# A four-layer graph network: the two rows of node scores made by turning a repeated column

## The chip, the cores and the metric

One core of a Trainium2 chip runs the whole program. The metric is the device time of one execution in microseconds, as a median of several.

## The reference, cut to what matters

There are 16 graphs of 512 nodes with 256 features. Each graph passes through four layers, each of them `x = x + layer(relu(layernorm(x)), adj)`. Two of them weigh the adjacency by a score of the pair of nodes:

```
layer 0:  Xw = h @ Wv + bv;  sj = Xw @ aw[:256];  si = Xw @ aw[256:]
          e = leaky_relu(sj[j] + si[i] + ab);  alpha = adj * exp(e), rows divided by their sum
          H = sum over k of Xk @ Wk[k] + bk[k], with Xk multiplied by alpha from one k to the next
layer 1:  s = (h @ w) @ a;  A = tanh((s[i] + s[j]) / 8) * 8, leaky, exp, times adj, rows normalised
          out = A @ h @ w, times the row sum of adj
layer 2:  attention with 8 heads of 32 features, scores times 2 * adj, softmax
layer 3:  neighbours' mean, concatenated with x, times W, relu
```

The pair scores need one node's score as a column (one value per partition) and the other node's as a **row** of 512 values that stands in every partition. The change is in how these two rows, of si in layer 0 and of s in layer 1, are made.

## The kernel before, in words

Nodes lie in 4 blocks of 128 partitions, features in 2 blocks. Every engine goes once through one list, SEQUENCE, and issues its own parts of it in that order. The list comes from ORDER (from line 35), a list of words `name:index:lag` written out by hand: one pass of it, a step, works on graph t - lag of each word, so that layer 0 of one graph, attention of the graph before it and layer 3 of one still older are interleaved. Nothing overtakes anything on an engine: a part that waits holds up all parts behind it on its engine. Each part counts up a semaphore of its name, and readers wait for it.

PSUM has 8 banks, handed out in turn by hand_out_banks (line 146) to the TensorE parts in their order. A part takes a bank only when the reader of what lay there eight banks earlier is done; a score part takes four banks at once.

TensorE's parts that matter here (lines 343 to 513):

- `product3` (line 357) makes a product of features and weights as three products of rounded fp32r halves (high times high, high times low, low times high), each over 2 feature blocks, so six matmuls. `g_ab` (layer 0, 512 columns), `g_c` (layer 0, 256 columns of values, one of sj and one column of zero weights), `y` (layer 1, 256 columns, one of s, one of zeros), and qk, v, z use it.
- `si` (line 410) and `s1` (line 431) are product3 with a weight block whose 128 columns are all the same (`w_si`, `w_s1`), against all 512 nodes. So the row comes out in all 128 partitions, by six matmuls of 512 columns.
- `turn` transposes one 128x512 tile of attention probabilities by four 128x128 transposes (line 467), `score` makes four heads' 128x512 scores (line 460), `weight` multiplies probabilities with values, `out2` (line 489) waits for `ctx`, the copy of what weight left. `hop1`, `hop2`, `agg1` and `adj3` are aggregations over nodes (line 385): four products for each of four blocks. The first block of agg1 waits, product by product, for alpha1:0 to alpha1:3.

ScalarE copies the row out of PSUM into `row` (`si_copy` line 550, `s1_copy` line 575). In layer 0, `e_pre` (line 562) then makes leaky_relu(row + sj) for each block. In layer 1, `y_copy` (lines 570, 571) copies the column of s, times 0.125, to `s8` and the values to `gg`; `t_tanh` (line 580) reads row and s8, VectorE's `t_max` (line 783) is the leaky part, `t_exp` (line 584) the exponential, and VectorE's `alpha1` (line 787) the product with adj. ScalarE also does the `exp` of attention (line 596) and `p_copy` (line 608), which copies each turned tile out.

VectorE's `g_bias` (lines 747, 748) reads the column of sj and the values of g_c out of PSUM; `mask` (line 826) multiplies scores with adj and takes the row's peak, 16 to 32 of them a graph; `inverse` (line 831) follows each exp. GpSimd's `negate` follows each mask, its `scale` each inverse, and turn waits for scale.

Where the two rows stand in ORDER before:

```
... turn:5:2 si:0:1 negate:10:2 g_c:1:1 ... g_bias:1:1 p_copy:5:2 exp:8:2 si_copy:0:1 score:3:2 ...
... low1:1:2 s1:0:2 s1_copy:0:2 deg:0:1 y:0:2 y:1:2 y_copy:0:2 t_tanh:0:2 y:2:2 y:3:2 adj3:0:3 ...
```

Of the kernel before, what the change touches and what calls it, by code (L numbers as in the profile page):

```python
# [5 lines left out]
F32 = mybir.dt.float32  # L6
F32R = mybir.dt.float32r
# [37 lines left out]
    z_copy:1:3 z:3:3 high1:1:2 z_copy:2:3 z_copy:3:3 low1:1:2 s1:0:2 s1_copy:0:2 deg:0:1 y:0:2 y:1:2 y_copy:0:2  # L45
    t_tanh:0:2 y:2:2 y:3:2 adj3:0:3 t_max:0:2 deg:1:1 y_copy:1:2 y_copy:2:2 t_tanh:1:2 y_copy:3:2 t_exp:0:2
# [20 lines left out]
    scale:11:2 exp:12:2 g_bias:3:1 e_pre:2:1 negate:14:2 inverse:12:2 g_ab:0:1 score:4:2 p_copy:8:2 e_pre:3:1
    mask:16:2 turn:9:2 g_copy:0:1 turn:10:2 mask:17:2 g_ab:1:1 negate:15:2 turn:11:2 negate:16:2 x_bias:1:2
    p_copy:9:2 exp:13:2 mask:18:2 inverse:13:2 exp:14:2 weight:0:2 inverse:14:2 p_copy:10:2
    p_copy:11:2 exp:15:2 mask:19:2 scale:12:2 scale:13:2 scale:14:2 turn:12:2 turn:13:2  # L70
    turn:14:2 p_copy:12:2 g_ab:2:1 inverse:15:2 negate:17:2 e_exp:0:1 ctx:0:2 scale:15:2 g_copy:1:1
    score:5:2 turn:15:2 p_copy:13:2 alpha0:0:1 e_exp:1:1 exp:16:2 p_copy:14:2 mask:20:2 p_copy:15:2 x_bias:2:2
    e_exp:2:1 e_exp:3:1 inverse:16:2 g_ab:3:1 weight:1:2 alpha0:1:1 g_copy:2:1 mask:21:2 negate:18:2 mask:22:2
    exp:17:2 negate:19:2 mask:23:2 g_copy:3:1 alpha0:2:1 scale:16:2 alpha0:3:1 inverse:17:2 turn:16:2 exp:18:2
    negate:20:2 score:6:2 scale:17:2 hop1:0:1 negate:21:2 exp:19:2 exp:20:2 negate:22:2 inverse:18:2 scale:18:2
    turn:17:2 inverse:19:2 sum1:0:1 negate:23:2 mask:24:2 inverse:20:2 ctx:1:2 scale:19:2 turn:18:2 negate:24:2
    p_copy:16:2 exp:21:2 p_copy:17:2 mask:25:2 inverse:21:2 scale:20:2 hop1:1:1 x_bias:3:2 exp:22:2 negate:25:2
    inv1:0:1 sum1:1:1 exp:23:2 hop1:2:1 mask:26:2 mix1:0:1 inverse:22:2 inv1:1:1 sum1:2:1 negate:26:2
    inverse:23:2 mix1:1:1 exp:24:2 inv1:2:1 turn:19:2 mask:27:2 scale:21:2 hop1:3:1 negate:27:2 p_copy:18:2
    mix1:2:1 sum1:3:1 scale:22:2 exp:25:2 p_copy:19:2 inv1:3:1 turn:20:2 mix1:3:1 p_copy:20:2 turn:21:2  # L80
    p_copy:21:2 inverse:24:2 scale:23:2 exp:26:2 inverse:25:2 exp:27:2 score:7:2 scale:24:2 mask:28:2
# [80 lines left out]
def gnn_program(nc, x_in, adj_in, Wv0, bv0, aw0, ab0, Wk0, bk0, w1, a1, Wq, bq, Wk, bk, Wv, bv, Wo, bo, W3, out):  # L162
    with ExitStack() as ctx:
        def sb(name, shape, dt=F32):
            return ctx.enter_context(nc.sbuf_tensor(name, shape, dt))
# [41 lines left out]
        sj = sb("sj", [P, NT])  # L207
        s8 = sb("s8", [P, NT])
# [10 lines left out]
        w_si = [sb(f"w_si{i}", [P, DC, P], F32R) for i in range(2)]  # L219
        w_s1 = [sb(f"w_s1{i}", [P, DC, P], F32R) for i in range(2)]  # L220
# [122 lines left out]
        def _(pe):  # L343
# [44 lines left out]

            for part in SEQUENCE:
# [127 lines left out]
        def _(act):  # L517
            for part in SEQUENCE:
                name, i, g = part
                par = g % 2  # L520
                if name in ("high0", "high1", "high2", "high3"):
                    layer = int(name[-1])
                    if i == 0:
                        if layer == 0:
# [51 lines left out]
                elif name == "t_tanh":  # L576
# [3 lines left out]
                    act.activation(alpha[:, i, :], row, ACT.Tanh, scale=0.125, bias=s8[:, i:i + 1])\  # L580
# [88 lines left out]
        def _(dve):  # L669
# [18 lines left out]
            def split_blocks(weight, n):  # L688
                for c in range(DC):
                    dve.tensor_scalar(weight[0][:, c, :], one_block, col[:, n, c:c + 1], None, ALU.mult)\  # L690
                        .then_inc(s_prep, mark())
                dve.wait_ge(s_prep, prepared[0])
                for c in range(DC):
                    dve.scalar_tensor_tensor(out=weight[1][:, c, :], in0=one_block, scalar=col[:, n, c:c + 1],
                                             in1=weight[0][:, c, :].bitcast(F32), op0=ALU.mult, op1=ALU.subtract)\
                        .then_inc(s_prep, mark())

            for part in SEQUENCE:
# [41 lines left out]
                elif name == "g_bias":  # L740
                    if i == 0:
                        dve.wait_ge(done["x1"], at("x1", NT - 1, g - 1))
                        dve.wait_ge(done["e_pre"], at("e_pre", NT - 1, g - 1))
# [112 lines left out]
                elif name == "weights0":  # L856
# [17 lines left out]
                    for c in range(DC):  # L874
                        for n, lo in ((1, 0), (2, D), (0, 2 * D)):
                            pairs.append((wg, (c, lo, D), raw_k0[:, n, c, :]))
                        pairs.append((wg, (c, 3 * D, 1), col[:, 0, c:c + 1]))
                    split_columns(pairs, "g")
                    split_blocks(w_si, 1)
                    dve.wait_ge(s_prep, prepared[0])  # L880
                    dve.memset(dmax[:, 0:1], 0.0).then_inc(done["weights0"], 1)  # L881
                elif name == "weights1":
# [7 lines left out]
                    split_blocks(w_s1, 2)  # L890
# [46 lines left out]
```

## Time and profile before

| | |
|---|---|
| median of 3 runs | 1647.44 us (1647.42 to 1647.61) |
| the profiled execution's own time | 1649.34 us |
| its span, first to last instruction | 1647.5 us |
| TensorE busy | 1576.8 us, 96% |
| VectorE, ScalarE, GpSimd busy | 69%, 62%, 43% |
| mean granted TensorE clock | 0.995 of full |

PE is TensorE's matmuls and PEld its weight loads, which run beside them. Matmuls are pipelined, so their busy time and their single durations say more than they cost: what a group costs is read from its start to the start of the next group. Times in the rows are from the start of the span. One step of the list takes some 99 us; the rows below are from the steps in the middle or near the end of the program.

### The profile page before, as it was taken

The numbers are of one execution on the slowest core, as the hardware profiler recorded it, in microseconds if no ns is written. First come the engines' busy times: TensorE is split into PE (matmuls) and PEld (weight loads), VectorE is DVE, ScalarE is ACT, GpSimd is POOL, SyncE is SP. The second block draws the span as 40 slices with busy tenths as digits, with TensorE's granted clock in tenths as the row PEclk, the third lists the DMA queues.
The fourth block names the chain that finished last, engine by engine and source line by source line (L and its number), as shares of the span: only waits on it lengthen the run. The fifth ranks groups of instructions, "written<-read, shape, count | busy, mean of one in ns | idle before, by whom it ended". The sixth has DMA issues, their size and how long they took to land.

```text
span 1647.5 us, 31562 instructions
## 1 busy us (share of the span) xinstructions
PE 1576.8 (96%) x10716; PEld 1230.8 (75%) x10716; DVE 1132.5 (69%) x3659; ACT 1023.7 (62%) x2381; POOL 701.9 (43%) x1607
## 2 busy tenths in 40 slices
PE   4799999999999999999999999999999999999987
PEld 3677878777787877878777787877878777787855
DVE  5576857768586676857768586676857768586663
ACT  2276593856748476593856748476583856648473
POOL 0055352544525355352544525355352534525362
PEclk9899999999999999999999999999999999999999
DMA  4000010000000000010000000000010000000000
GB/s 159 1 14 27 14 40 14 14 27 27 27 13 14 26 27 26 14 40 14 14 27 26 27 14 14 27 27 27 14 39 14 14 27 26 27 14 14 1 14 13
DMA packets 30190, 39.51 MB, mean 24 GB/s; under 512 B 2000, under 2 KB 21456, under 8 KB 30032
## 3 DMA queue, kind: packets, MB, share of 16 engines
q1 hardware_dynamic: 30032, 37.49, 6.9%
q8 instruction: 88, 1.44, 0.4%
q14 instruction: 70, 0.57, 0.1%
HBM read 29.10 MB, written 8.39 MB: 23 GB/s over the span
## 4 chain that ended last, share of the span: by engine, by line
PE 87%; DVE 5%; POOL 3%; ACT 2%; issue 2%; DMA 1%; SPq 0%; ACTq 0%; DVEq 0%; POOLq 0%
PE bank L385 27%; PE bank L365 24%; PE bank L467 14%; PE bank L478 7%; PE bank L460 6%; PE bank L489 4%; PE bank L398 3%; POOL rstd L649 2%; DVE ht L737 1%; POOL var_eps L645 1%; ACT ht L538 1%; PE bank L420 1%; DMA probs_t<-in_L_gnn_bk_dram 1%; ACT probs_t L608 0%; DVE g L775 0%
## 5 line engine op out<-in xcount | busy, mean ns | idle before, releaser
L664 POOL TENSOR_SCALAR scores<-scores,inverse 128x512 f32<-128x512 f32 x512 | 359.6, 708 | 165.6 <-DVE inverse L831 163.8
L826 DVE CUSTOM_DVE_ANT_0 scores<-bank,adj 128x512 f32<-128x512 f32 x512 | 334.1, 683 | 87.0 <-PE bank L460 85.7
L596 ACT ACTIVATE scores<-scores,minus_peak 128x512 f32<-128x512 f32 x512 | 369.4, 727 | 29.0 <-POOL minus_peak L659 28.9
L608 ACT COPY probs_t<-bank 128x512 f32<-128x512 f32 x512 | 280.4, 596 | 61.6 <-PE bank L467 61.5
L645 POOL TENSOR_SCALAR var_eps<-mean_var 128x1 f32<-128x1 f32 x256 | 67.0, 262 | 569.6 <-DVE mean_var L717 568.0
L467 PEld LDWEIGHTS bank<-ident,scores 128*128 128x128 f32 x2048 | 228.1, 140 | 93.4 <-issue 45.1
L467 PE MATMUL bank<-ident,scores 128*128 128x128 f32 x2048 | 277.5, 276 | 2.7 <-POOL scores L664 2.7
L385 PE MATMUL bank<-gg,alpha 128*128 128x257 f32 x1024 | 236.4, 383 | 3.3 <-DVE alpha L787 3.3
L385 PEld LDWEIGHTS bank<-gg,alpha 128*128 128x128 f32 x1024 | 190.8, 190 | 42.4 <-issue 16.7
L365 PE MATMUL bank<-wg,ht 128*128 128x258 f32 (+1 forms) x768 | 166.9, 354 | 13.5 <-DVE dmax L881 12.9
L538 ACT ACTIVATE ht<-bank 128x512 fp32r<-128x512 f32 x128 | 71.0, 593 | 173.5 <-PE bank L398 173.5
L659 POOL TENSOR_SCALAR minus_peak<-peak 128x1 f32<-128x1 f32 x512 | 96.9, 196 | 166.2 <-DVE peak L826 166.2
L649 POOL TENSOR_TENSOR rstd<-var_eps,minus_half 128x1 f32<-128x1 f32 x256 | 148.5, 580 | 21.3
L460 PE MATMUL bank<-k,q 32*128 32x512 f32 x1024 | 143.7, 639 | 0.8 <-ACT probs_t L608 0.8
L365 PEld LDWEIGHTS bank<-wg,ht 128*128 128x128 f32 x768 | 120.5, 192 | 27.9 <-DVE dmax L881 13.3
L556 ACT COPY adj_t<-bank 128x512 f32<-128x512 f32 x64 | 34.5, 608 | 153.2 <-PE bank L385 144.3
L478 PE MATMUL bank<-probs_t,v 128*32 128x256 f32 x2048 | 123.8, 382 | 2.2 <-ACT probs_t L608 2.2
L385 PE MATMUL bank<-u,alpha 128*128 128x256 f32 x512 | 118.7, 379 | 1.4 <-DVE g L775 1.4
L831 DVE RECIPROCAL inverse<-sums 128x1 f32<-128x1 f32 x512 | 73.3, 156 | 63.4 <-ACT scores L596 61.8
L385 PE MATMUL bank<-z,adj_t 128*128 128x256 f32 x512 | 115.6, 379 | 0.0
L737 DVE SCALAR_TENSOR_TENSOR ht<-bank,ht 128x512 fp32r<-128x512 f32 x128 | 83.8, 686 | 35.8 <-ACT ht L538 35.8
L365 PE MATMUL bank<-ht,wqkv 128*128 128x512 f32 x384 | 97.6, 403 | 10.2 <-ACT ht L538 8.5
(110 smaller groups left out, 2456.0 us busy)
## 6 DMA issues: line engine op xcount, KB each, us to landing
adj<-in_adj_dram SPq DMA_DIRECT2D x16, 1024.0 KB, 5.2
x_raw<-in_x_dram SPq DMA_DIRECT2D x16, 512.0 KB, 3.9
out_dram<-x SPq DMA_DIRECT2D x16, 512.0 KB, 2.9
probs_t<-in_L_gnn_Wk_dram SPq DMA_DIRECT2D x4, 256.0 KB, 7.0
probs_t<-in_L_gnn_Wv_dram SPq DMA_DIRECT2D x2, 256.0 KB, 6.5
probs_t<-in_L_gnn_W_dram SPq DMA_DIRECT2D x1, 512.0 KB, 6.0
probs_t<-in_L_gnn_bk_dram SPq DMA_DIRECT2D x3, 128.0 KB, 7.5
probs_t<-in_L_gnn_aw_dram SPq DMA_DIRECT2D x1, 256.0 KB, 6.9
```

Of the source, the lines that this page charges most:

```text
L365: last = pe.matmul(to, left(a, c), right(b, c), start=(n == 0 and c == 0), stop=(n == 2 and c == DC - 1))
L385: last = pe.matmul(to, weights[:, j, i * P:(i + 1) * P], values[:, j, :], start=(j == 0), stop=(j == NT - 1))
L460: last = pe.matmul(to[head][:, :], q[par][mine, c, r * P:(r + 1) * P], k[par][mine, c, :], start=True, stop=True)
L467: last = pe.transpose(to[:, c * P:(c + 1) * P], scores[:, i % RING, c * P:(c + 1) * P], ident[:, :])
L478: last = pe.matmul(to[head * HD:(head + 1) * HD, 0:2 * P], v[par][:, c, lo:lo + HD], probs_t[:, i % 2, head, c, :], start=(c == 0), stop=( ...
L596: act.activation(scores[:, s, :], scores[:, s, :], ACT.Exp, bias=minus_peak[:, s:s + 1], accum_out=sums[:, s:s + 1]).then_inc(done["exp"], 1)
L608: act.copy(probs_t[:, unit % 2, head, :, half * P:(half + 1) * P], bank[b][:, :].rearrange("p (c n) -> p c n", n=P)).then_inc(done["p_copy ...
L649: pool.tensor_tensor(rstd[layer][:, i:i + 1], var_eps[:, layer, i:i + 1], minus_half[:, :], ALU.pow)\
L659: pool.tensor_scalar(minus_peak[:, s:s + 1], peak[:, s:s + 1], -1.0, 0.0, ALU.mult, ALU.add)\
L664: pool.tensor_scalar(scores[:, s, :], scores[:, s, :], inverse[:, s:s + 1], 0.0, ALU.mult, ALU.add)\
L737: dve.scalar_tensor_tensor(out=ht[layer][1][:, i, :], in0=bank[b][:, :], scalar=0.0, in1=ht[layer][0][:, i, :].bitcast(F32), op0=ALU.max, ...
L826: dve.tensor_tensor_reduce(scores[:, s, :], bank[b][:, :], adj[par][:, r, :], MASK_SCALE, LOWEST, ALU.mult, ALU.max, peak[:, s:s + 1]).the ...
```

## The change

The column that was zero weights in g_c now holds the si weights, so that g_c gives si as a column too, and `g_bias` copies it to `s_i`. For layer 1 the column s8 is there already. A row is then made from a column by four transposes, each of one block's column repeated 128 times by a step of zero. The si row needs all four g_bias, the s row all four y_copy, so both parts move later in ORDER. The repeated weight blocks, their preparation, and two waits of ScalarE fall away. Tanh reads a row that is already times 0.125.

```diff
@@ ORDER, layer 1 @@
-    z_copy:1:3 z:3:3 high1:1:2 z_copy:2:3 z_copy:3:3 low1:1:2 s1:0:2 s1_copy:0:2 deg:0:1 y:0:2 y:1:2 y_copy:0:2
-    t_tanh:0:2 y:2:2 y:3:2 adj3:0:3 t_max:0:2 deg:1:1 y_copy:1:2 y_copy:2:2 t_tanh:1:2 y_copy:3:2 t_exp:0:2
+    z_copy:1:3 z:3:3 high1:1:2 z_copy:2:3 z_copy:3:3 low1:1:2 deg:0:1 y:0:2 y:1:2 y_copy:0:2 y:2:2 y:3:2 deg:1:1
+    y_copy:1:2 y_copy:2:2 y_copy:3:2 s1:0:2 adj3:0:3 s1_copy:0:2 t_tanh:0:2 t_tanh:1:2 t_max:0:2 t_exp:0:2
@@ ORDER, layer 0 @@
-    turn:5:2 si:0:1 negate:10:2 g_c:1:1 x3:3:3 g_bias:1:1 p_copy:5:2 exp:8:2 si_copy:0:1 score:3:2 store:0:3
-    inverse:7:2 mask:12:2 inverse:8:2 exp:9:2 e_pre:0:1 e_pre:1:1 scale:6:2 inverse:9:2 mask:13:2 turn:6:2
+    turn:5:2 negate:10:2 g_c:1:1 x3:3:3 g_bias:1:1 p_copy:5:2 exp:8:2 score:3:2 store:0:3 inverse:7:2 mask:12:2
+    inverse:8:2 exp:9:2 scale:6:2 inverse:9:2 mask:13:2 turn:6:2 negate:11:2 exp:10:2 scale:7:2 exp:11:2 g_c:2:1
+    scale:8:2 g_bias:2:1 scale:9:2 negate:12:2 turn:7:2 mask:14:2 inverse:10:2 scale:10:2 mask:15:2 p_copy:6:2
+    inverse:11:2 negate:13:2 p_copy:7:2 g_c:3:1 turn:8:2 scale:11:2 exp:12:2 g_bias:3:1 si:0:1 si_copy:0:1
+    e_pre:0:1 e_pre:1:1 e_pre:2:1 negate:14:2 inverse:12:2 g_ab:0:1 score:4:2 p_copy:8:2 e_pre:3:1 mask:16:2
+    turn:9:2 g_copy:0:1 turn:10:2 mask:17:2 g_ab:1:1 negate:15:2 turn:11:2 ...
...
+            def row_of(part, columns_of):
+                name, _, g = part
+                to = take(part)[0]
+                for i in range(NT):
+                    last = pe.transpose(to[:, i * P:(i + 1) * P], columns_of[:, i:i + 1].to_broadcast([P, P]), ident[:, :])
+                last.then_inc(done[name], 1)
...
                 elif name == "si":
-                    product3(take(part)[0][:, :], columns(w_si, 0, P), all_nodes(0), "right", g, 0, True)\
-                        .then_inc(done["si"], 1)
+                    pe.wait_ge(done["g_bias"], at("g_bias", NT - 1, g))
+                    row_of(part, s_i)
...
                 elif name == "s1":
-                    product3(take(part)[0][:, :], columns(w_s1, 0, P), all_nodes(1), "right", g, 1, True)\
-                        .then_inc(done["s1"], 1)
+                    pe.wait_ge(done["y_copy"], at("y_copy", NT - 1, g))
+                    row_of(part, s8)
...
-                            act.wait_ge(done["s1"], at("s1", 0, g))
...
-                            act.wait_ge(done["si"], at("si", 0, g + 2 - 1))
...
-                    act.activation(alpha[:, i, :], row, ACT.Tanh, scale=0.125, bias=s8[:, i:i + 1])\
+                    act.activation(alpha[:, i, :], row, ACT.Tanh, bias=s8[:, i:i + 1])\
...
                 elif name == "g_bias": (for i == 0)
+                        dve.wait_ge(done["si"], at("si", 0, g - 1))
...
                     dve.tensor_scalar(sj[:, i:i + 1], s_col, e_const[:, 0:1], None, ALU.add)
+                    dve.tensor_copy(s_i[:, i:i + 1], bank[b][:, D + 1:D + 2])
...
-                        dve.memset(wg[a][:, :, WG - 1:WG].bitcast(F32), 0.0).then_inc(s_prep, mark())
+                        pairs.append((wg, (c, 3 * D + 1, 1), col[:, 1, c:c + 1]))
-                    split_blocks(w_si, 1)
...
-                    split_blocks(w_s1, 2)
```

## Rows read from the trace of the kernel before

**Rows 1.** The page, busy time (share of the span) and instructions of each engine.

```profile
PE 1576.8 (96%) x10716; PEld 1230.8 (75%) x10716; DVE 1132.5 (69%) x3659; ACT 1023.7 (62%) x2381; POOL 701.9 (43%) x1607
```

**Rows 2.** The timeline, weight loads around si; columns: start, us, engine, line, operation.

```profile
1290.95 1.24 PEld L365 LDWEIGHTS bank<-ht,w_si 128*128 128x128 f32 x6
1292.23 0.91 PEld L365 LDWEIGHTS bank<-wg,ht 128*128 128x128 f32 x6
...
1296.63 0.47 PEld L467 LDWEIGHTS bank<-ident,scores 128*128 128x128 f32 x4
1297.07 1.25 PEld L365 LDWEIGHTS bank<-wg,ht 128*128 128x128 f32 x6
...
1299.75 0.85 PEld L467 LDWEIGHTS bank<-ident,scores 128*128 128x128 f32 x8 [0.76 <-ACT probs_t L608]
```

**Rows 3.** The timeline, weight loads around s1.

```profile
1351.61 1.35 PEld L365 LDWEIGHTS bank<-ht,w_s 128*128 128x128 f32 x6
1353.01 3.08 PEld L365 LDWEIGHTS bank<-wy,ht 128*128 128x128 f32 x24
1356.02 5.06 PEld L385 LDWEIGHTS bank<-z,adj_t 128*128 128x128 f32 x24
```

**Rows 4.** The timeline around ctx, where TensorE waits for a short copy.

```profile
1336.38 0.37 ACT L615 COPY ctx_n<-bank 128x256 f32<-128x256 f32 x1 [2.75 <-PE bank L478]
...
1336.90 1.97 PE L489 MATMUL bank<-wo_t,ctx_n 128*128 128x256 f32 x8 [0.64 <-ACT ctx_n L615]
```

**Rows 5.** The timeline, ScalarE and VectorE from s1_copy to alpha1:3.

```profile
1353.44 0.59 ACT L575 COPY u<-bank 128x512 f32<-128x512 f32 x1 [0.81 <-PE bank L365]
1354.16 0.17 ACT L570 ACTIVATE s<-bank 128x1 f32<-128x1 f32 x1
1354.23 0.37 ACT L571 COPY gg<-bank 128x256 f32<-128x256 f32 x1
1354.69 0.72 ACT L580 ACTIVATE alpha<-u,s 128x512 f32<-128x512 f32 x1
...
1355.45 0.69 DVE L783 SCALAR_TENSOR_TENSOR alpha<-alpha 128x512 f32<-128x512 f32 x1 [3.23 <-ACT alpha L580]
...
1356.87 0.68 ACT L584 ACTIVATE alpha<-alpha 128x512 f32<-128x512 f32 x1
...
1359.40 1.89 DVE L787 TENSOR_TENSOR alpha<-alpha,adj_t 128x512 f32<-128x512 f32 x3
```

**Rows 6.** The timeline, VectorE from mask:11 to g_bias:3, with score:3 on TensorE.

```profile
1291.78 0.69 DVE L826 CUSTOM_DVE_ANT_0 scores<-bank,adj 128x512 f32<-128x512 f32 x1
...
1293.28 1.14 PE L460 MATMUL bank<-k,q 32*128 32x512 f32 x8
...
1294.60 0.69 DVE L826 CUSTOM_DVE_ANT_0 scores<-bank,adj 128x512 f32<-128x512 f32 x1 [0.59 <-PE bank L460]
...
1297.76 0.20 DVE L747 TENSOR_SCALAR sj<-bank,e_const 128x1 f32<-128x1 f32 x1
...
1297.88 0.41 DVE L748 TENSOR_TENSOR g<-bank,bias 128x256 f32<-128x256 f32 x1
```

**Rows 7.** The timeline, ScalarE's e_pre:0 and 1, and p_copy:8.

```profile
1293.92 1.32 ACT L562 ACTIVATE alpha<-u,sj 128x512 f32<-128x512 f32 x2
...
1298.83 0.58 ACT L608 COPY probs_t<-bank 128x512 f32<-128x512 f32 x1
```

**Rows 8.** The timeline, preparation of the repeated block w_si on VectorE.

```profile
24.91 0.48 DVE L690 TENSOR_SCALAR w_si<-z,col 128x128 fp32r<-128x128 f32 x2
```

**Rows 9.** Windows; columns: stretch, length, busy of five engines, PEclk (granted), DMA share, GB/s.

```profile
1289.70:1290.95 1.25, 1.25 (x16) 1.25 (x12) 1.01 (x3) 0.93 (x4) 0.40 (x3) 1.00 0.00 0
...
1627.70:1632.00 4.30, 4.30 (x10) 3.43 (x11) 0.69 (x2) 0.58 (x1) 0.00 (x0) 0.50 0.00 0
```

**Rows 10.** The timeline, TensorE after the last graph's attention.

```profile
1625.05 0.44 PE L398 MATMUL bank<-ident,z 128*128 128x128 f32 x2 [2.44 <-DVE z L731]
...
1627.70 8.55 PE L365 MATMUL bank<-w3t,ht 128*128 128x512 f32 x24 [1.35 <-ACT ht L538]
```

More of the change, by code:

```diff
@@ L62 @@
     turn:3:2 mask:11:2 scale:5:2 exp:7:2 p_copy:3:2 negate:8:2 turn:4:2 x_bias:0:2 p_copy:4:2 negate:9:2
-    turn:5:2 si:0:1 negate:10:2 g_c:1:1 x3:3:3 g_bias:1:1 p_copy:5:2 exp:8:2 si_copy:0:1 score:3:2 store:0:3
-    inverse:7:2 mask:12:2 inverse:8:2 exp:9:2 e_pre:0:1 e_pre:1:1 scale:6:2 inverse:9:2 mask:13:2 turn:6:2
-    negate:11:2 exp:10:2 scale:7:2 exp:11:2 g_c:2:1 scale:8:2 g_bias:2:1 scale:9:2 negate:12:2 turn:7:2
-    mask:14:2 inverse:10:2 scale:10:2 mask:15:2 p_copy:6:2 inverse:11:2 negate:13:2 p_copy:7:2 g_c:3:1 turn:8:2
@@ L67 @@
[L67 to L81, printed above, removed]
@@ L82 @@
-    inverse:26:2 mask:29:2 turn:22:2 turn:23:2 negate:28:2 mask:30:2 turn:24:2 mask:31:2 exp:28:2 p_copy:22:2
-    scale:25:2 scale:26:2 inverse:27:2 negate:29:2 inverse:28:2 p_copy:23:2 exp:29:2 hop2:0:1 inverse:29:2
-    negate:30:2 turn:25:2
+    turn:5:2 negate:10:2 g_c:1:1 x3:3:3 g_bias:1:1 p_copy:5:2 exp:8:2 score:3:2 store:0:3 inverse:7:2 mask:12:2
+    inverse:8:2 exp:9:2 scale:6:2 inverse:9:2 mask:13:2 turn:6:2 negate:11:2 exp:10:2 scale:7:2 exp:11:2 g_c:2:1
+    scale:8:2 g_bias:2:1 scale:9:2 negate:12:2 turn:7:2 mask:14:2 inverse:10:2 scale:10:2 mask:15:2 p_copy:6:2
@@ new lines @@
+    inverse:11:2 negate:13:2 p_copy:7:2 g_c:3:1 turn:8:2 scale:11:2 exp:12:2 g_bias:3:1 si:0:1 si_copy:0:1
+    e_pre:0:1 e_pre:1:1 e_pre:2:1 negate:14:2 inverse:12:2 g_ab:0:1 score:4:2 p_copy:8:2 e_pre:3:1 mask:16:2
+    turn:9:2 g_copy:0:1 turn:10:2 mask:17:2 g_ab:1:1 negate:15:2 turn:11:2 negate:16:2 x_bias:1:2 p_copy:9:2
+    exp:13:2 mask:18:2 inverse:13:2 exp:14:2 weight:0:2 inverse:14:2 p_copy:10:2 p_copy:11:2 exp:15:2 mask:19:2
+    scale:12:2 scale:13:2 scale:14:2 turn:12:2 turn:13:2 turn:14:2 p_copy:12:2 g_ab:2:1 inverse:15:2 negate:17:2
@@ new lines @@
+    e_exp:0:1 ctx:0:2 scale:15:2 g_copy:1:1 score:5:2 turn:15:2 p_copy:13:2 alpha0:0:1 e_exp:1:1 exp:16:2
+    p_copy:14:2 mask:20:2 p_copy:15:2 x_bias:2:2 e_exp:2:1 e_exp:3:1 inverse:16:2 g_ab:3:1 weight:1:2 alpha0:1:1
+    g_copy:2:1 mask:21:2 negate:18:2 mask:22:2 exp:17:2 negate:19:2 mask:23:2 g_copy:3:1 alpha0:2:1 scale:16:2
+    alpha0:3:1 inverse:17:2 turn:16:2 exp:18:2 negate:20:2 score:6:2 scale:17:2 hop1:0:1 negate:21:2 exp:19:2
+    exp:20:2 negate:22:2 inverse:18:2 scale:18:2 turn:17:2 inverse:19:2 sum1:0:1 negate:23:2 mask:24:2
@@ new lines @@
+    inverse:20:2 ctx:1:2 scale:19:2 turn:18:2 negate:24:2 p_copy:16:2 exp:21:2 p_copy:17:2 mask:25:2
+    inverse:21:2 scale:20:2 hop1:1:1 x_bias:3:2 exp:22:2 negate:25:2 inv1:0:1 sum1:1:1 exp:23:2 hop1:2:1
+    mask:26:2 mix1:0:1 inverse:22:2 inv1:1:1 sum1:2:1 negate:26:2 inverse:23:2 mix1:1:1 exp:24:2 inv1:2:1
+    turn:19:2 mask:27:2 scale:21:2 hop1:3:1 negate:27:2 p_copy:18:2 mix1:2:1 sum1:3:1 scale:22:2 exp:25:2
+    p_copy:19:2 inv1:3:1 turn:20:2 mix1:3:1 p_copy:20:2 turn:21:2 p_copy:21:2 inverse:24:2 scale:23:2 exp:26:2
@@ L85 @@
+    inverse:25:2 exp:27:2 score:7:2 scale:24:2 mask:28:2 inverse:26:2 mask:29:2 turn:22:2 turn:23:2 negate:28:2
+    mask:30:2 turn:24:2 mask:31:2 exp:28:2 p_copy:22:2 scale:25:2 scale:26:2 inverse:27:2 negate:29:2
+    inverse:28:2 p_copy:23:2 exp:29:2 hop2:0:1 inverse:29:2 negate:30:2 turn:25:2
 """
@@ L207, in gnn_program @@
         sj = sb("sj", [P, NT])
+        s_i = sb("s_i", [P, NT])
         s8 = sb("s8", [P, NT])
@@ L218, in gnn_program @@
         wy = [sb(f"wy{i}", [P, DC, D + 2], F32R) for i in range(2)]
-        w_si = [sb(f"w_si{i}", [P, DC, P], F32R) for i in range(2)]
-        w_s1 = [sb(f"w_s1{i}", [P, DC, P], F32R) for i in range(2)]
         wqkv = [sb(f"wqkv{i}", [P, DC, 3 * D], F32R) for i in range(2)]
@@ L410, in _ @@
                 elif name == "si":
-                    if g == 0:
-                        pe.wait_ge(done["weights0"], 1)
-                    product3(take(part)[0][:, :], columns(w_si, 0, P), all_nodes(0), "right", g, 0, True)\
-                        .then_inc(done["si"], 1)
+                    pe.wait_ge(done["g_bias"], at("g_bias", NT - 1, g))
+                    row_of(part, s_i)
                 elif name == "turn_adj":
@@ L431, in _ @@
                 elif name == "s1":
-                    if g == 0:
-                        pe.wait_ge(done["weights1"], 1)
-                    product3(take(part)[0][:, :], columns(w_s1, 0, P), all_nodes(1), "right", g, 1, True)\
-                        .then_inc(done["s1"], 1)
+                    pe.wait_ge(done["y_copy"], at("y_copy", NT - 1, g))
+                    row_of(part, s8)
                 elif name == "agg1":
@@ L686, in split_columns @@
                                       ALU.subtract).then_inc(s_prep, mark())
[L688 to L696, printed above, removed]
             for part in SEQUENCE:
```

## The prediction

> **What bounds the kernel now.** I read the busy times first: TensorE works 96% of the span [rows 1], the next engine 69%. So the reader should expect that TensorE's time, and only that, is worth something, and that whatever makes TensorE wait is paid in full. Next I read the order of weight loads around the two products that go [rows 2, 3], because starts of successive groups give what a group really costs on TensorE. Then came the engines that would have to deliver earlier than now: ScalarE and VectorE behind s1 [rows 5], VectorE and ScalarE beside si [rows 6, 7]. Last I looked for a place where TensorE already waits for a short copy [rows 4], and at what the granted clock does after waits [rows 9, 10].
>
> **What is removed.** The s1 product holds TensorE from 1351.61 to 1353.01, 1.40 us [rows 3], the si product from 1290.95 to 1292.23, 1.28 us [rows 2]: 2.68 us a graph, 42.9 us in 16 graphs.
>
> **What is added.** Four transposes a row. A turn, also four, goes from 1296.63 to 1297.07, 0.44 us [rows 2]. Repeated columns as weights do not occur in the trace. Lower bound 0.44, since the same shape is loaded; upper bound 0.85, four times the 0.21 us that each matmul of the si product takes (1.28 over 6). I take 0.44, the row of the same operation. Two rows cost 0.88 us a graph, so without any wait the change would save 1.80 us a graph, 28.8 us. The third part is the waits.
>
> **The s row.** Now s1 stands behind all four y. Where y:3 ends, TensorE has nothing it may do until y_copy:3 is through. The nearest rows are those of ctx: a copy of 0.37 us idles TensorE 0.64 us [rows 4]. Here a multiply goes ahead of the copy and delays it by 0.07 (1354.16 to 1354.23, [rows 5]): 0.71 us, and about 0.2 us for loads that no longer run under the last matmuls; the reader of s1 started 0.43 after the following loads [rows 3, 5], which bounds that from above as nought does from below. I take 0.9 us, bounds 0.7 and 1.1. In the present order this copy ended under adj3, so nobody waited for it. Removed 1.40, added 0.44 and 0.9: almost level, 0.06 us gained.
>
> Then the chain behind the row starts later. From s1's first load it is 0.7 us to its end (0.44 of loads and the tail of the last matmul), 0.59 for s1_copy and some 0.08 for two handovers: tanh:0 starts 1.37 after it. From tanh:0 to the end of t_max:0 it is 0.76 + 0.69 = 1.45, then exp:0 0.68 with handovers of 0.04, then on VectorE, in the list's order, alpha1:0, t_max:2, t_max:3 at 0.60 each (three alpha1 in 1.89, the last of them 0.69 long), then 1.89 for alpha1:1 to 3 [rows 5]: 5.86. So alpha1:3 ends 7.23 us after s1's first load, and TensorE sees it at 7.35. TensorE gets to the fourth product of agg1:0 at 0.44 + 5.09 for adj3:0 to 2 (their loads, 5.06 long from 1356.02, [rows 3]) + 3 x 0.42 (5.09 over 12) = 6.80. It is 0.55 us short. Now alpha1:3 ends at 1361.29 [rows 5] and that product is due near 1362.4 (1356.02 + 5.09 + 1.27, [rows 3]), 1.1 us of slack, which the tanh:0 started under y has bought. Bounds nought and 1.0. The s row then costs 0.5 us net a graph (-0.06 + 0.55), bounds -0.3 and +1.1.
>
> **The si row.** Three waits.
>
> First, score:3. It is now due 1.28 earlier, at 1292.00 instead of 1293.28, but its four banks include the one that mask:11 frees; mask:11 ends at 1291.78 + 0.69 = 1292.47 [rows 6], seen at 1292.59 with the 0.12 to 0.15 that the ctx copy took to be seen [rows 4]. The si product covered this; 0.6 us comes back. Bounds 0.3 and 0.8.
>
> Second, si itself. It needs g_bias:3, and in VectorE's queue that stands behind mask:12 to 15, g_bias:2 and inverses. From score:3's start to mask:12's it is 1.32 us (1293.28, 1294.60); from mask:12 to the end of g_bias:3, 1297.88 + 0.41 = 1298.29, it is 3.69 [rows 6] with VectorE without a pause. Two copies to s_i come in on the way, at 0.12 each, what sj takes before its neighbour starts (1297.76, 1297.88). With the handover, si can start 1.32 + 3.69 + 0.24 + 0.12 = 5.37 after score:3. TensorE gets there 3.79 after it (1297.07 - 1293.28, [rows 2, 6]), as both g_c and turn:6 to 8 stay where they are. The wait is 1.58, and it doesn't depend on when score:3 starts, since the masks follow the scores. Bounds 1.2 and 1.8.
>
> Third, what is queued behind si_copy on ScalarE: e_pre:0 to 2, and only then p_copy:8, whose bank turn:10 needs. From si's first load: 0.7 to its end, 0.62 with si_copy, 0.03, three e_pre in 1.9 (0.66 each, [rows 7]), p_copy:8 0.58 [rows 7], handover 0.12: 3.95. TensorE reaches turn:10 at 0.44 + 2.68 (g_ab:0 and score:4, 1297.07 to 1299.75) + 0.44 = 3.56 [rows 2]. Wait 0.4, bounds nought and 0.9. Now e_pre:0 and 1 run at 1293.92 and p_copy:8 is through at 1299.41 [rows 7].
>
> The si row: -1.28 + 0.44 + 0.6 + 1.58 + 0.4 = **+1.74 us** a graph, bounds +0.7 and +2.7.
>
> **What costs nothing.** The copies to s_i outside that chain (0.12 each on an engine at 69%); tanh with or without its scale; the two waits that ScalarE loses, whose events come before others it keeps; VectorE's new wait for the last graph's si in g_bias:0, which is a whole step old. No DMA moves. At the start w_si is no longer built: 0.48 us for its high half [rows 8], about 0.6 for the low one, against four copies and subtractions of one column; as TensorE stands waiting for it, some 0.8 us is gained, once. In the first graph the s chain has no adj3 to run under and costs 1 to 2 us; its si has no masks ahead of it and gains 1. I let these cancel.
>
> **Sum.** 0.5 + 1.74 = 2.24 us a graph, in the 15 graphs that have a neighbour: 33.6 us. The profiled execution took 1649.34 around a span of 1647.5; this gives it 1682.9. The median of the runs is 1.9 lower, and from it, 1647.44 + 33.6 = **1681 us**, 2.0% slower. (0.2%, 3.3 us, is about what a measurement can tell from no change.)
>
> **The rivals.**
>
> - *The waits are covered* (0.13, faster). VectorE has pauses, 0.59 before mask:12 [rows 6]; if the earlier TensorE pulled all masks forward, g_bias:3 would be there in time. Then si saves 0.84, and with s1 level (0.12 by its lower terms) it is 0.96 x 16 = 15 us: 1632; with no wait at all, 1619. It decides where g_bias:3 ends against turn:8's last load. Against it: mask:12 can't precede score:3, and the distance of 3.69 is pure work.
> - *They balance* (0.07). Both rows at their lower bounds, -0.3 + 0.7, with the third wait gone and the second smaller: 1647 and a little, within 0.2%.
> - *Only si pays* (0.14, slower). The alpha chain fits under adj3: s1 gains 0.06, si costs 1.74, 1.68 x 15 = 25: 1673. For it: ScalarE's pipelining is tighter in places than I add up.
> - *ScalarE falls behind* (0.06, slower). From si_copy on it works through 2 e_pre more than before while exp:13 to 15 queue; if turn:12 and 15 also wait, 0.8 us a graph more, 12 us: 1693.
> - *The clock falls* (0.07, slower). After a wait of 2.44 us the grant was 0.50, the 1.2 GHz level [rows 9, 10], and 24 products of 512 columns took 8.55 us [rows 10] against 5.1 by the si product's 1.28 for six [rows 2]. A fall a graph behind si's wait costs about 3.4 us, 51 in all: 1732. Against: my longest wait is 1.6, and a stretch of turns alone has a grant of 1.00 [rows 9]. The Trainium skill's "TensorE: Matmul & The Clock Gate", Part 4: PE-mode transpose, says that transposes don't count as busy for the clock, which would speak for this rival, as transposes follow each wait; the trace so far doesn't agree, a stretch with twelve of them keeps the full grant.
> - That the rows are not made by transposes at all isn't a rival; the code leaves no other way.
>
> **How the numbers follow.** The forecast has 0.53 of the chance, at 1681; the terms' bounds put it between 1660 and 1695 (not all at one end). Slower is 0.53 + 0.14 + 0.06 + 0.07 = 0.80, same 0.07, faster 0.13. The range leaves out the fallen clock and the covered waits, 0.20, and holds the rest: 1646 to 1696. The cases of slower alone hold most of it.
>
> **What would show it.** In the changed profile: row groups of 128 transposes with the tiles s_i and s8, near 0.44 us from start to start; TensorE waiting 15 or 16 times for g_bias (VectorE) at the transposes, 1.2 to 1.8 us each, and 16 times for y_copy, about 0.7 idle; waits at agg1's line for alpha1, some 0.5 us a graph; scores that wait for a mask; turn waiting for p_copy; the step some 101 us in place of 99; TensorE's busy share near 92%. If the clock in the stretch behind si is below 1.00, the last rival holds. If si starts within 0.3 us of turn:8's loads, my chain on VectorE is wrong, and so is the sign.

## The result, and the profile after

The changed kernel takes **1674.32 us** (median of 4 runs, 1673.48 to 1674.74) against 1647.53 of the kernel before beside it: 1.016 times as long, 95% interval 1.0146 to 1.0175. The forecast was 1681, slower. The profiled execution took 1674.6 with a span of 1672.8.

First the busy times of the whole execution, then the waits of TensorE's matmuls from 98 to 1585 us, which leaves out the start and the tail (columns of the second: waiting line, releaser, us in total, times, longest):

```profile
PE 1561.2 (93%) x10652; PEld 1205.2 (72%) x10652; DVE 1129.0 (67%) x3717; ACT 1036.3 (62%) x2381; POOL 710.0 (42%) x1607
```

```profile
PE bank L392 <- DVE g L740: 16.8, 15, 1.1
PE bank L462 <- DVE peak L818: 10.6, 15, 1.0
PE bank L491 <- ACT ctx_n L615: 9.6, 15, 0.6
PE bank L392 <- ACT gg L571: 7.9, 15, 0.5
...
PE bank L469 <- ACT probs_t L608: 2.6, 15, 0.2
```

TensorE is busy 15.6 us less than in [rows 1], and yet the span is 25 us longer. Line 392 is the four transposes: those of s_i wait 15 times for g_bias:3, those of s8 (shown as `s`) 15 times for y_copy:3. Line 462 is score:3 waiting for mask:11, line 469 is turn:10 waiting for p_copy:8. The kernel before had none of these in its middle, only the ctx wait of the third line, and smaller ones. The table gives each wait from the modelled end of the matmul before it; measured from start to start of the weight loads, as below, the same waits are longer: 1.40 us for 1.1, and 0.79 for 0.5.

The weight loads around si in the changed kernel, to set beside [rows 2]:

```profile
1311.60 0.78 PEld L363 LDWEIGHTS bank<-wg,ht 128*128 128x128 f32 x6
1313.23 0.34 PEld L462 LDWEIGHTS bank<-k,q 32*128 32x128 f32 x8 [0.86 <-DVE peak L818]
...
1316.61 0.47 PEld L469 LDWEIGHTS bank<-ident,scores 128*128 128x128 f32 x4
1318.45 0.41 PEld L392 LDWEIGHTS bank<-ident,s_i 128*128 128x128 f32 x4 [1.37 <-DVE g L740]
1318.83 1.24 PEld L363 LDWEIGHTS bank<-wg,ht 128*128 128x128 f32 x6
1320.44 0.31 PEld L462 LDWEIGHTS bank<-k,q 32*128 32x128 f32 x8 [0.37 <-issue]
1321.51 0.42 PEld L469 LDWEIGHTS bank<-ident,scores 128*128 128x128 f32 x4 [0.76 <-issue]
1322.34 0.42 PEld L469 LDWEIGHTS bank<-ident,scores 128*128 128x128 f32 x4 [0.41 <-ACT probs_t L608]
```

Turn:8 starts at 1316.61 and needs 0.44 as in [rows 2], so si was due at 1317.05. It starts at 1318.45, 1.40 us late. Its four transposes then hold TensorE only 0.38 us, to 1318.83. Turn:10 is due 0.44 after turn:9's 1321.51 and comes at 1322.34, 0.39 late. VectorE and ScalarE in the same stretch, to set beside [rows 6, 7]:

```profile
1314.57 0.69 DVE L818 CUSTOM_DVE_ANT_0 scores<-bank,adj 128x512 f32<-128x512 f32 x1 [0.26 <-PE bank L462]
...
1317.91 0.15 DVE L739 COPY s_i<-bank 128x1 f32<-128x1 f32 x1
...
1317.98 0.42 DVE L740 TENSOR_TENSOR g<-bank,bias 128x256 f32<-128x256 f32 x1
...
1319.19 0.59 ACT L550 COPY u<-bank 128x512 f32<-128x512 f32 x1 [1.37 <-PE bank L392]
1319.86 1.95 ACT L562 ACTIVATE alpha<-u,sj 128x512 f32<-128x512 f32 x3
...
1321.72 0.56 ACT L608 COPY probs_t<-bank 128x512 f32<-128x512 f32 x1
```

From mask:12's start to the end of g_bias:3 VectorE works 3.83 us (1314.57 to 1318.40) without a pause. Then ScalarE does si_copy and three e_pre, and p_copy:8 ends at 1322.28, just before turn:10 starts. The loads around the s row, beside [rows 3]:

```profile
1373.74 3.07 PEld L363 LDWEIGHTS bank<-wy,ht 128*128 128x128 f32 x24
1377.54 0.41 PEld L392 LDWEIGHTS bank<-ident,s 128*128 128x128 f32 x4 [0.73 <-ACT gg L571]
1377.93 5.05 PEld L383 LDWEIGHTS bank<-z,adj_t 128*128 128x128 f32 x24
1383.00 0.41 PEld L383 LDWEIGHTS bank<-gg,alpha 128*128 128x128 f32 x2
1383.64 0.30 PEld L383 LDWEIGHTS bank<-gg,alpha 128*128 128x128 f32 x2 [0.23 <-issue]
1384.24 0.30 PEld L383 LDWEIGHTS bank<-gg,alpha 128*128 128x128 f32 x2 [0.31 <-issue]
1384.84 1.16 PEld L383 LDWEIGHTS bank<-gg,alpha 128*128 128x128 f32 x6 [0.30 <-issue]
```

With the 3.01 us that the y group takes in [rows 3], s1 was due at 1376.75 and is 0.79 late. Agg1:0's loads then come in pairs some 0.6 apart, one pair a product, where a product took some 0.42 before. Each pair starts some 0.1 after an alpha1 ends:

```profile
1382.84 1.89 DVE L779 TENSOR_TENSOR alpha<-alpha,adj_t 128x512 f32<-128x512 f32 x3
```

The last of these three ends at 1384.73, and the fourth product's loads start at 1384.84. The table of waits shows nothing of this, because the matmuls' modelled ends overlap; only the starts of the loads show it.

Two measures are used below: the median time, and the **step**, from one graph's first y load to the next one's (before: 1155.62 to 1254.32, 98.70 us; changed: 1173.00 to 1273.36, 100.36). 15 steps of 1.66 more are 24.9 us, of the 25.3 by which the two profiled executions differ. Within each profiled execution the steps after the first agree to 0.12 us, except that most of them have one that is some 0.35 longer; each step given below is one of those that agree.

### The profile page after: what moved, and what is told of

Same layout as the page of the kernel before. It is cut to its first block, busy times and chain, and to the rows that moved or that the text cites. A ratio compares the mean times of both kernels' runs of the same rounds, so it can differ in the third digit from the quotient of the medians.

```text
span 1672.8 us, 31492 instructions
## 1 busy us (share of the span) xinstructions
PE 1561.2 (93%) x10652; PEld 1205.2 (72%) x10652; DVE 1129.0 (67%) x3717; ACT 1036.3 (62%) x2381; POOL 710.0 (42%) x1607
## 3 DMA queue, kind: packets, MB, share of 16 engines
HBM read 29.10 MB, written 8.39 MB: 22 GB/s over the span
## 4 chain that ended last, share of the span: by engine, by line
PE 83%; DVE 7%; ACT 5%; issue 3%; DMA 1%; SPq 0%; POOL 0%; ACTq 0%; DVEq 0%; POOLq 0%
PE bank L383 27%; PE bank L363 21%; PE bank L469 11%; PE bank L462 7%; PE bank L480 7%; PE bank L491 4%; DVE scores L818 3%; PE bank L404 3%; PE bank L392 1%; ACT ht L538 1%; ACT alpha L562 1%; ACT probs_t L608 1%; PE bank L424 1%; DVE g L740 1%; ACT u L550 1%
## 5 line engine op out<-in xcount | busy, mean ns | idle before, releaser
L469 PE MATMUL bank<-ident,scores 128*128 128x128 f32 x2048 | 280.9, 276 | 5.3 <-POOL scores L664 2.7
L383 PE MATMUL bank<-gg,alpha 128*128 128x257 f32 x1024 | 243.8, 388 | 5.0 <-DVE alpha L779 4.8
L659 POOL TENSOR_SCALAR minus_peak<-peak 128x1 f32<-128x1 f32 x512 | 103.5, 208 | 193.0 <-DVE peak L818 192.9
```

What stands on the lines that cost most here:

```text
L383: last = pe.matmul(to, weights[:, j, i * P:(i + 1) * P], values[:, j, :], start=(j == 0), stop=(j == NT - 1))
L469: last = pe.transpose(to[:, c * P:(c + 1) * P], scores[:, i % RING, c * P:(c + 1) * P], ident[:, :])
L659: pool.tensor_scalar(minus_peak[:, s:s + 1], peak[:, s:s + 1], -1.0, 0.0, ALU.mult, ALU.add)\
```

## The experiments

Every kernel is timed beside the kernel before, and its ratio to it is given with the 95% interval; "changed kernel" is the one above.

**One part at a time.** First the si row alone, with the s row's product, its place in ORDER and its tanh scale put back:

```diff
 elif name == "s1":
-    pe.wait_ge(done["y_copy"], at("y_copy", NT - 1, g))
-    row_of(part, s8)
+    product3(take(part)[0][:, :], columns(w_s1, 0, P), all_nodes(1), "right", g, 1, True).then_inc(done["s1"], 1)
 ORDER
-low1:1:2 deg:0:1 y:0:2 y:1:2 y_copy:0:2 y:2:2 y:3:2 deg:1:1 y_copy:1:2 y_copy:2:2 y_copy:3:2 s1:0:2 adj3:0:3 s1_copy:0:2 t_tanh:0:2
+low1:1:2 s1:0:2 s1_copy:0:2 deg:0:1 y:0:2 y:1:2 y_copy:0:2 t_tanh:0:2 y:2:2 y:3:2 adj3:0:3 t_max:0:2 deg:1:1 y_copy:1:2
```

> Only the si row is turned; the s row is made by the product in its old place. Theory (waits in the layer 0 part: score:3 for mask:11, si for g_bias:3, turn:10 for p_copy:8, net 1.5 us a graph): 15 x 1.5 = 22.6 us less some 0.8 at the start, so 1669 us. Rival (the s row costs as much as forecast, 0.5 us a graph or more, and si the smaller rest): 1665 or less.

It took 1669.40 us, 1.0127 times the kernel before (1.0112 to 1.0142), step 100.10. Then the s row alone, as an edit of the kernel before:

```diff
 elif name == "s1":
-    product3(take(part)[0][:, :], columns(w_s1, 0, P), all_nodes(1), "right", g, 1, True).then_inc(done["s1"], 1)
+    pe.wait_ge(done["y_copy"], at("y_copy", NT - 1, g))
+    row_of(part, s8)
 ORDER
-low1:1:2 s1:0:2 s1_copy:0:2 deg:0:1 y:0:2 y:1:2 y_copy:0:2 t_tanh:0:2
+low1:1:2 deg:0:1 y:0:2 y:1:2 y_copy:0:2 y:2:2 y:3:2 deg:1:1 y_copy:1:2 y_copy:2:2 y_copy:3:2 s1:0:2 adj3:0:3 s1_copy:0:2 t_tanh:0:2
```

> Only the s row is turned; si stays a product. Theory (saves 1.40, adds 0.39 for four transposes, 0.79 of wait for y_copy:3 and 0.43 behind alpha1, net 0.2 us a graph, and 1 us in the first graph): 1651 to 1653 us. Rival (the layer 1 part costs the forecast 0.5 us a graph): 1655 to 1657. Rival (it is no loss, the loads behind alpha1 only look late): 1647.

It took 1651.54, 1.0018 (1.0008 to 1.0027), step 98.81 (98.85 in most). So the si row makes up 1.40 us of the step, the s row 0.11 to 0.15 alone and 0.26 on top of si. Nearly all of the loss is in layer 0.

**Who stands behind whom.** P_copy:8 alone moves ahead of si_copy:

```diff
-inverse:11:2 ... g_bias:3:1 si:0:1 si_copy:0:1 e_pre:0:1 e_pre:1:1 e_pre:2:1 ... score:4:2 p_copy:8:2 e_pre:3:1
+inverse:11:2 ... g_bias:3:1 si:0:1 p_copy:8:2 si_copy:0:1 e_pre:0:1 e_pre:1:1 e_pre:2:1 ... score:4:2 e_pre:3:1
```

> As the changed kernel, but p_copy:8 stands ahead of si_copy on ScalarE; si keeps its place. Theory (turn:10 waits 0.4 us a graph because p_copy:8 is queued behind si_copy and three e_pre): 1674.3 - 6 = 1668 us. Rival (another wait takes its place, as g_copy:0 or exp:13 are late anyway): 1673 to 1674.

It took 1669.51, ratio 1.0126 (1.0111 to 1.0141), step 99.96. That step is 0.40 less than the changed kernel's, and the wait at the turns is gone. Next, g_bias:3 moves ahead of mask:15 and inverse:11 on VectorE:

```diff
-mask:15:2 p_copy:6:2 inverse:11:2 negate:13:2 p_copy:7:2 g_c:3:1 turn:8:2 scale:11:2 exp:12:2 g_bias:3:1 si:0:1
+p_copy:6:2 negate:13:2 p_copy:7:2 g_c:3:1 turn:8:2 scale:11:2 exp:12:2 g_bias:3:1 mask:15:2 inverse:11:2 si:0:1
```

> As the changed kernel, but VectorE does g_bias:3 ahead of mask:15 and inverse:11. Theory (si waits for g_bias:3 because of the masks ahead of it in VectorE's queue): g_bias:3 ends some 0.7 us sooner, bounded by g_c:3, so 15 x 0.7 = 10 us less, 1664 us. Rival (mask:15 then holds something up as long, or the wait is the transposes' own start): 1672 or more.

It took 1664.73, 1.0107 (1.0092 to 1.0122), step 99.66. The wait for g_bias:3 falls from 16.8 us to 6.7, and each of the other waits stays as long as it was:

```profile
PE bank L461 <- DVE peak L817: 10.6, 15, 1.0
...
PE bank L391 <- DVE g L739: 6.7, 15, 0.5
```

**The wait covered.** Si goes behind score:4, and two exp and p_copy:8 ahead of si_copy, so that neither TensorE nor ScalarE stands idle:

```diff
-exp:12:2 g_bias:3:1 si:0:1 si_copy:0:1 e_pre:0:1 e_pre:1:1 e_pre:2:1 negate:14:2 inverse:12:2 g_ab:0:1 score:4:2
-p_copy:8:2 e_pre:3:1 mask:16:2 ...
+exp:12:2 g_bias:3:1 negate:14:2 inverse:12:2 g_ab:0:1 score:4:2
+p_copy:8:2 exp:13:2 exp:14:2 si:0:1 si_copy:0:1 e_pre:0:1 mask:16:2 ...
```

(e_pre:1 to 3 follow where exp:13 and 14 were, and behind exp:15.)

> As the changed kernel, but si stands behind score:4 on TensorE, and exp:13, exp:14 and p_copy:8 ahead of si_copy on ScalarE. Theory (TensorE waits 1.40 for g_bias:3 and 0.39 for p_copy:8, and both get covered): 1674.3 - 15 x 1.79 = 1647.5 us. Rival (the wait only moves, ScalarE being the next bound there): 1660 or more. Rival (the transposes themselves are dear): hardly below 1674.

It took 1669.44, 1.0125 (1.0108 to 1.0142), step 100.02: the first rival. The wait for g_bias:3 is gone, but one came back in another place with nearly its old size, at g_ab:1. The weight loads of that stretch:

```profile
1217.05 0.41 PEld L391 LDWEIGHTS bank<-ident,s_i 128*128 128x128 f32 x4 [0.76 <-issue]
1217.43 0.90 PEld L468 LDWEIGHTS bank<-ident,scores 128*128 128x128 f32 x8
1219.71 1.23 PEld L362 LDWEIGHTS bank<-wg,ht 128*128 128x128 f32 x6 [1.37 <-ACT gg L543]
```

Banks are handed out in the list's order. With si behind score:4, the part eight banks ahead of g_ab:1 is no longer si but g_ab:0, and its reader g_copy:0 was queued behind si_copy. One word moved ahead on ScalarE mends it:

```diff
-p_copy:8:2 exp:13:2 exp:14:2 si:0:1 si_copy:0:1 e_pre:0:1 mask:16:2 turn:9:2 g_copy:0:1
+p_copy:8:2 exp:13:2 g_copy:0:1 exp:14:2 si:0:1 si_copy:0:1 e_pre:0:1 mask:16:2 turn:9:2
```

> As e3_si_late, with g_copy:0 moved ahead of exp:14 and si_copy on ScalarE. In e3 TensorE waited 1.1 us a graph (1.4 in weight loads) at g_ab:1 for the bank that g_copy:0 frees, which was queued behind si_copy and e_pre:0. Theory (the si row's loss is only who stands behind whom): that wait goes, 1669.4 - 15 x 1.4 = 1648 us. Rival (ScalarE has no room there, the wait goes to the next reader): 1662 or more.

It took 1649.04, 1.0009 (1.0000 to 1.0019), step 98.63: 25 us less than the changed kernel, with both rows still turned. The transposes and the copies to s_i are all still there, so what the change lost in layer 0 was the place of its parts in the queues, and not the parts themselves.

**A version that beats both.** The same, with the s row by the product in its old place:

```diff
 elif name == "s1":
-    pe.wait_ge(done["y_copy"], at("y_copy", NT - 1, g))
-    row_of(part, s8)
+    product3(take(part)[0][:, :], columns(w_s1, 0, P), all_nodes(1), "right", g, 1, True).then_inc(done["s1"], 1)
```

> Order of e5_si_late_gcopy for si, the s row by the product in its old place. Theory: e5 less the s row's net loss of 0.2 us a graph and 1 us in the first: 1644 us, 2 to 4 under the kernel before; the si product's 1.28 us is replaced by 0.39, but 0.8 of wait for mask:11 is left. Rival: same as the kernel before or above.

It took 1642.97, 0.9975 (0.9965 to 0.9984), step 98.41. The si row by transposes gains when its wait is covered: 0.29 us a step on the kernel before. What keeps it from more is score:3's wait for mask:11, 0.8 us, which the product had covered. Next, g_c:2 moves into that gap (and g_bias:2 and g_c:3 move earlier with it):

```diff
-g_bias:1:1 p_copy:5:2 exp:8:2 score:3:2 store:0:3 inverse:7:2 mask:12:2 ... turn:6:2 ... turn:7:2
+g_bias:1:1 p_copy:5:2 exp:8:2 g_c:2:1 score:3:2 store:0:3 inverse:7:2 g_bias:2:1 mask:12:2 ... turn:6:2 g_c:3:1 ... turn:7:2
```

> As e7_si_late_s_product, with g_c:2 ahead of score:3, g_bias:2 ahead of mask:12 and g_c:3 ahead of turn:7. Theory (the wait of 0.8 us of score:3 for mask:11 is uncovered by the si product's removal, and g_c:2 can stand in it): 15 x 0.6 = 9 us less than e7, 1635 us. Rival (turn:7 and turn:8 then wait for scale:7 and 8, which don't come sooner): no gain on e7.

It took 1642.31, 0.9966 (0.9951 to 0.9980), step 98.16. Of the 15 waits for mask:11 the table has one of 0.4 us left, but turn:8 comes at 1190.73 where 1190.32 was due. The interval overlaps that of the version without it, so the median doesn't tell whether anything is won; the profiled steps say 0.25 us, some 4 us in all where 9 were expected. Next, turn:8 moves behind g_ab:0:

```diff
-... turn:8:2 scale:11:2 exp:12:2 ... g_ab:0:1 score:4:2 ...
+... scale:11:2 exp:12:2 ... g_ab:0:1 turn:8:2 score:4:2 ...
```

> As e8_gc_ahead, with turn:8 behind g_ab:0 on TensorE. In e8 the wait of score:3 for mask:11 went, but turn:8 then waited 0.4 us a graph for scale:8. Theory (this wait is covered by g_ab:0): 6 us less than e8, 1636 us. Rival (p_copy:8 and with it mask:16 get late and wait in its place): 1642 us.

It took 1642.99, 0.9974 (0.9964 to 0.9984), step 98.42. The steps lose the gain again, and the table of waits has one line that was not in it before:

```profile
PE bank L464 <- ACT gg L547: 8.2, 15, 0.6
```

That is score:5, one of whose four banks comes free only with g_copy:1. Next, ctx:0 and g_copy:1 move ahead of e_exp:0:

```diff
-p_copy:12:2 g_ab:2:1 inverse:15:2 negate:17:2 e_exp:0:1 ctx:0:2 scale:15:2 g_copy:1:1 score:5:2
+p_copy:12:2 g_ab:2:1 inverse:15:2 negate:17:2 ctx:0:2 g_copy:1:1 e_exp:0:1 scale:15:2 score:5:2
```

> As e11_turn8_later, with ctx:0 and g_copy:1 ahead of e_exp:0 on ScalarE. In e11 the wait for scale:8 was gone, and score:5 waited 0.55 us a graph for the bank that g_copy:1 frees. Theory (each loss is a place in a queue and can be moved away while ScalarE has idle time behind it): 8 us less than e11, 1635 us. Rival (ScalarE is full there, e_exp:0 and exp:16 get late and hold up the next parts): 1641 to 1643.

It took 1640.77 (1637.46 to 1641.74), 0.9953 (0.9939 to 0.9966), step 98.13. This is the lowest median here, but its interval overlaps that of the kernel with g_c:2 moved, and its step is 0.03 shorter than that one's, within what steps of one execution differ by. The expected 8 us were 2 by the median and 4 by the steps. The waits of the scores are all but gone from the table; weight:1 now comes 1.76 us behind g_ab:3 (1202.72 to 1204.48), late for a p_copy, where it came 1.60 behind it in the kernel with g_c:2 moved:

```profile
1204.48 1.48 PEld L482 LDWEIGHTS bank<-probs_t,v 128*32 128x32 f32 x32 [0.52 <-ACT probs_t L611]
```

So it came out close to the rival, which had put 1641 to 1643 with ScalarE full. Its busy time (the fourth) over this stretch of the same kernel, in the columns of [rows 9], is 11.52 of 11.60 us:

```profile
1194.60:1206.20 11.60, 11.46 (x111) 7.49 (x109) 6.08 (x21) 11.52 (x25) 5.57 (x11) 1.00 0.01 2
```

With two of its parts moved ahead, another came late.

**The chain behind the s row.** S1 moves behind adj3:0, so that there is work under the wait for y_copy:3:

```diff
-y_copy:3:2 s1:0:2 adj3:0:3 s1_copy:0:2
+y_copy:3:2 adj3:0:3 s1:0:2 s1_copy:0:2
```

> As the changed kernel, but s1 stands behind adj3:0 on TensorE, so that adj3:0 covers the wait for y_copy:3. Theory (the chain from s1 over tanh to alpha1:3, 7.2 us from s1's first load in the changed kernel, already sets agg1:0's last product): 0.8 us of wait for y_copy:3 goes, the wait at agg1:0 grows from 0.4 to about 2.2, 1 us a graph more, 1689 us. Rival (the chain has slack, as the waits of the profile show none for alpha1 in the steady state): 1674.3 - 12 = 1662 us.

It took 1690.14, 1.0256 (1.0241 to 1.0272), 15.8 us over the changed kernel. The wait for y_copy is gone, and alpha1 now stands in the table of waits:

```profile
PE bank L382 <- DVE alpha L778: 18.7, 28, 1.2
```

So the chain from the row over tanh to alpha1:3 already set when agg1:0's later products ran in the changed kernel. Had it had slack, this kernel would be up to 12 us faster (15 times 0.79) and not 16 slower.

**The transposes themselves.** Each row is made twice:

```diff
-                for i in range(NT):
+                for i in [*range(NT), *range(NT)]:
```

> As the changed kernel, but each of the two rows is made twice over, eight transposes in place of four; the output is the same. Theory (four transposes of a repeated column cost 0.39 us, the chains behind them being pushed back by as much): 32 x 0.4 = 13 us more, 1687 us. Rival (they cost as much as the product's matmuls, 0.85 for four, their start hidden in the wait so far): 1701 us. Rival (covered): 1674.

It took 1687.98, 1.0245 (1.0231 to 1.0259): 13.7 us more than the changed kernel for 32 more sets of four, 0.43 us a set. In the trace, eight take 0.82 us, from 1227.68 to 1228.50:

```profile
1227.68 0.85 PEld L392 LDWEIGHTS bank<-ident,s_i 128*128 128x128 f32 x8 [1.37 <-DVE g L740]
1228.50 1.24 PEld L363 LDWEIGHTS bank<-wg,ht 128*128 128x128 f32 x6
```

## Why the prediction came out as it did

The sign came out as forecast, and all five named waits stand where they were put. The sum was 33.6 us and 26.8 were measured: 2.24 us a step against 1.66.

- **The operation.** Four transposes of a repeated column: 0.44 forecast, 0.38 to 0.39 from start to start in the changed kernel, 0.43 by doubling. The lower bound held: a column repeated by a step of zero costs as much as 128 different ones, 0.82 us for eight transposes here as for the eight of turn:9 and turn:10 in [rows 2], whose successor starts at 1300.57.
- **Si's wait for g_bias:3.** 1.58 forecast, 1.40 measured. Score:3 to si was put at 5.37 and is 5.19 (its matmuls start at 1313.26). The copies to s_i cost VectorE 0.07 each on the way instead of 0.12 (3.83 for 3.69 + 0.24), and TensorE saw the result 0.05 us after it instead of 0.12.
- **Score:3 for mask:11.** 0.6 forecast, 0.8 measured (due 0.82 after g_c:1's first matmul at 1311.62, started 1313.26). Against it, the si product held the matmuls 1.48 us (1290.98 to 1292.46), not the 1.28 of its loads. That these two errors cancel is luck.
- **Turn:10 for p_copy:8.** 0.4 forecast, 0.39 measured, 0.40 of step when undone.
- **The si row in all.** +1.74 forecast; +1.40 as a step when alone (100.10 - 98.70). From score:2 to turn:11 the changed kernel takes 14.74 us (1309.27 to 1324.01) and the one before 13.23 (1288.62 to 1301.85), 1.51. Counted from the y before, the loads of the kernel with si alone come some 1.5 later than before from turn:10 up to layer 3's second product (1.49 there), and 1.40 later at the next y: the 0.1 is made up in small pieces, most of it at the end.
- **The s row.** +0.5 forecast, 0.11 to 0.15 alone, 0.26 in the changed kernel. The wait for y_copy:3 is 0.79 (0.9 forecast). The alpha chain took 7.19 us from s1's first load to the end of alpha1:3 (1377.54 to 1384.73; 7.23 forecast), and the loads of agg1:0's fourth product come 1.84 behind its first, where they came 1.30 behind it before: 0.54 late (0.55). But it costs less than that, some 0.4: from agg1:0's first load to the qk product the changed kernel takes 12.63 us (1383.00 to 1395.63), the one before 12.22 (1361.11 to 1373.33). Behind a wait the next load follows after 0.11 instead of 0.22, which the forecast did not count on.
- **The start.** TensorE's first g_c begins 1.3 us earlier (24.92 for 26.22) where 0.8 was forecast; by turn_adj of the next graph, at 85.50 for 85.17, this is spent. That the first graph cancels held within 0.3 us.

So the mis-sized terms are four: si's wait for g_bias:3, 0.18 us too high; the cost behind alpha1, 0.14; the wait for y_copy:3, 0.11; and the two sets of transposes, 0.11 together. With them as measured the forecast's 2.24 would have been 1.70, and the step measured 1.66.

The rival "only si pays", at 1673, is nearer to the number than my forecast, but its mechanism, an alpha chain that fits under adj3, is refuted by the loads and by the kernel with s1 behind adj3:0. It is nearer because si's wait was shorter than forecast. Of the signs that the prediction named, the table of waits gives g_bias:3 1.1 us and y_copy:3 0.5, where 1.2 to 1.8 and 0.7 were to stand, and it has no alpha waits at all; the loads have all three.

"The waits are covered" did not happen, for the reason given against it: the masks follow the scores. "ScalarE falls behind" did not happen either: turn:12 follows weight:0 by 1.86 us (1324.77 to 1326.63), as by 1.87 before (1302.61 to 1304.48). The clock did not fall in the steps: the stretch from si on shows a grant of 1.00, and so does everything from 98 to 1585 us (columns as in [rows 9]).

```profile
1318.45:1325.00 6.55, 6.38 (x40) 4.27 (x44) 2.15 (x8) 5.72 (x11) 2.38 (x7) 1.00 0.01 3
98.00:1585.00 1487.00, 1426.91 (x9864) 1103.75 (x9863) 1023.00 (x3363) 962.08 (x2212) 659.29 (x1483) 1.00 0.06 21
1638.80:1641.40 2.60, 2.60 (x24) 2.60 (x25) 0.19 (x2) 2.60 (x8) 1.39 (x2) 1.00 0.00 0
```

By the Trainium skill's "TensorE: Matmul & The Clock Gate", Part 4: PE-mode transpose, transposes do not count as busy for the clock in the way that matmuls do. The trace does not bear that out: the grant is 1.00 behind each set of four after its 1.4 us wait, and through 24 turns in a row in the tail (the last line above). No run here has a longer stretch of transposes.

## What to carry to other kernels

On engines that work through a written list, an operation has two prices: its own length, and the place in the list that its inputs force on it. Here 43 us of matmuls were replaced by 12 to 14 us of transposes and the kernel became slower, since the new operand was ready only behind other engines' queues; the si row's transposes, put behind work that was at hand, made it a little faster than it had been before (by 0.25%). When a part moves in such a list, look also at whose bank each later part now gets, and at what stands ahead of its reader; and read starts of weight loads, not only the table of waits.

## What the runs showed of the hardware that I had not expected

The first graph's s chain, without adj3 to run under, left TensorE idle 3.64 us, where it was idle 2.11 us in the kernel before. The grant fell afterwards, as the windows of the changed kernel show:

```profile
70.70:74.30 3.60, 0.03 (x1) 0.00 (x0) 2.08 (x4) 3.35 (x6) 0.00 (x0) 1.00 0.00 0
74.30:76.20 1.90, 0.69 (x2) 0.33 (x3) 1.90 (x4) 1.90 (x4) 0.00 (x0) 0.66 0.00 0
76.20:80.00 3.80, 3.80 (x9) 3.05 (x10) 1.76 (x5) 0.09 (x1) 0.00 (x0) 0.50 0.02 4
```

The 30 aggregation matmuls that follow took 9.46 us where they had taken 8.48, so in this execution a microsecond of the 1.3 gained at the start went there. That is no fixed price of the idle time: the grant fell in the kernel before too (0.56 from 76.85 to 80.00), and in the other kernels that turn the s row, after the same 3.63 us of idle time, these matmuls took from 8.18 us (the s row alone turned) to 9.79 (g_copy:0 moved). With the product, after 2.11 to 2.13 us, they took 8.39 to 8.59. And TensorE's loads started 0.05 us after g_bias:3 and after y_copy:3 (1377.49 to 1377.54), where at ctx it took 0.12.
